# A selective scan and routed attention on one core: the loop over batches written out, softplus one step earlier

### What does this kernel compute?

```python
def layer1(x):                                   # x: layernorm of the input
    xp = einsum('bld,kd->blk', x, W_x)           # 64 + 16 + 16 columns: dt_lowrank, B, C
    dt = softplus(einsum('blr,dr->bld', xp[..., :64], W_dt) + b_dt)
    A = -exp(A_log)
    def step(h, inp):                            # over the 512 tokens
        h = exp(dt_t[:, :, None] * A) * h + dt_t[:, :, None] * B_t[:, None, :] * x_t[:, :, None]
        return h, einsum('bdn,bn->bd', h, C_t)
    return scan(step) + x * D_param
def layer2(x):                                   # x: layernorm of x + layer1
    rw = gating(x)                               # 16 experts, softmax over the chosen
    q, k, v = (sum_e rw[e] * (x @ proj[e]) for proj in (q_proj, k_proj, v_proj))
    attn = softmax(causal(q @ k.T / 8)) @ v
    return einsum('bted,edc->btc', attn[:, :, None, :] * rw[..., None], o_proj)
x = x + layer1(layernorm(x)); out = x + layer2(layernorm(x))
```

### What was edited?

The hardware loop goes: i = -1 to 18 are all written out, with constants in the waits. ScalarE runs the exponential and the logarithm of softplus in step 10, directly behind the absolute value and the copy of c, instead of at the end of step 11. VectorE adds max(z, 0) in step 11 instead of 12, ahead of the sums of experts 5 and 6. `dtp.0` and `dtp.1` are held until step 11, so the table deals the banks out in another order from step 11 to step 15: pt1, pt0 and the halves of experts 5, 6 and 7 go to banks 0; 1; 2, 3; 0, 1; 3, 0 instead of 0; 3; 0, 3; 0, 3; 1, 2.

```diff
-                 10: [("dtp.0", "prepare", 12), ("dtp.1", "prepare", 12), ("c", "prepare", n)]}.get(n, [])
+                 10: [("dtp.0", "prepare", 11), ("dtp.1", "prepare", 11), ("c", "prepare", n)]}.get(n, [])
...
         def iterations(eng, one):
 
-            for i in range(-1, 4):
-                one(i)
-            with eng.Fori(4, NB - 1) as i:
-                one(i)
-            for i in range(NB - 1, NB + 3):
+            for i in range(-1, NB + 3):
                 one(i)
...
                             empty(i, "c", c_next[:],
                                   shared("c")[:].rearrange("p (t k) -> p t k", t=T)[:, :, RANK + NS:LOW])
-                        if n == 11:
                             act.wait_ge(act_prep, step(ACT_PREP, "abs", b))
                             a.activation(sp[:], sp[:], ACT.Exp, scale=-1.0).then_inc(act_prep, 1)
                             act.wait_ge(act_prep, step(ACT_PREP, "exp", b))
...
-                    if "prepare" in on and n == 12:
+                    if "prepare" in on and n == 11:
                         b = i + 1
                         dve.wait_ge(act_prep, step(ACT_PREP, "softplus", b))
```

### Where does the old version spend its time?

One profiled execution on the slowest core, in us unless ns is written; L12 is line 12 of the kernel. 1 busy time (PEld: TensorE's weight loads), 2 busy tenths in 40 slices (PEclk: granted clock), 3 DMA queues, 4 the chain that ended last, 5 costly groups with the idle time before them and its releaser, 6 DMA issues.

```text
span 1672.5 us, 35104 instructions
## 1 busy us (share of the span) xinstructions
PE 1370.9 (82%) x11380; PEld 1194.2 (71%) x11380; DVE 1384.5 (83%) x3111; ACT 870.2 (52%) x1774; POOL 1139.3 (68%) x638
## 2 busy tenths in 40 slices
PE   2447678888889788888989888898988889898997
PEld 1336668777787778677777777777787777877885
DVE  3998988989889888888988988798898889889530
ACT  2656364655646375564646555363655646463211
POOL 3998577778778676777777777776777777675011
PEclk8557889999999999999999999899999999999997
DMA  4140303021311213031131303113130311210101
GB/s 167 69 178 30 137 1 140 27 115 40 140 40 63 115 38 125 15 139 39 54 124 38 134 7 139 39 62 116 38 128 13 139 39 68 97 39 2 39 1 38
DMA packets 40751, 124.20 MB, mean 74 GB/s; under 512 B 6145, under 2 KB 23746, under 8 KB 32194
## 3 DMA queue, kind: packets, MB, share of 16 engines
q1 hardware_dynamic: 40642, 123.03, 19.3%
HBM read 80.03 MB, written 8.91 MB: 53 GB/s over the span
## 4 chain that ended last, share of the span: by engine, by line
PE 37%; DVE 37%; issue 17%; ACT 5%; DVEq 2%; DMA 1%; POOL 1%; ACTq 0%; SPq 0%; POOLq 0%
PE mb L1118 15%; DVE h L877 14%; PE mb L1150 11%; DVE acc L923 7%; DVE y L903 6%; PE hT L1106 4%; PE mb L1222 2%; PE mb L1139 2%; ACT ytmp L602 1%; DVE x2a L903 1%; DVE st L829 1%; DVE st L833 1%; PE mb L1127 1%; ACT mixT L617 1%; DVE mx L1024 1%
## 5 line engine op out<-in xcount | busy, mean ns | idle before, releaser
L877 DVE TENSOR_TENSOR_SCAN h<-abar,v 128x512 f32<-128x512 f32 x512 | 620.1, 1215 | 35.3 <-issue 21.8
L591 ACT ACTIVATE abar<-dt,negA 128x512 f32<-128x512 f32 x480 | 332.1, 692 | 521.6 <-DVE h L877 521.6
L1118 PE MATMUL mb<-whi,xhi 128*128 128x192 f16 x2048 | 511.7, 250 | 80.3 <-DVE dt_next L1052 44.4
L486 POOL TENSOR_TENSOR v<-u,bb 128x1024 f32<-128x1024 f32 x224 | 529.7, 2368 | 8.3 <-DVE h L877 6.4
L1118 PE MATMUL mb<-whi,xlo 128*128 128x192 f16 x2048 | 511.3, 250 | 0.0
L1118 PE MATMUL mb<-wlo,xhi 128*128 128x192 f16 x2048 | 511.2, 250 | 0.0
L498 POOL TENSOR_TENSOR yside<-yside,ytmp 128x512 f32<-128x512 f32 x224 | 289.5, 1292 | 281.8 <-ACT ytmp L602 281.6
L1106 PE MATMUL hT<-ident,h 128*128 128x128 f32 x2048 | 305.4, 297 | 156.5 <-DVE h L877 154.8
L923 DVE SCALAR_TENSOR_TENSOR acc<-mb,rws,acc 128x192 f32<-128x192 f32 x896 | 316.9, 413 | 113.3 <-PE mb L1118 110.9
L1106 PEld LDWEIGHTS hT<-ident,h 128*128 128x128 f32 x2048 | 253.8, 154 | 194.3 <-DVE h L877 106.3
L1118 PEld LDWEIGHTS mb<-whi,xhi 128*128 128x128 f16 x2048 | 203.9, 100 | 94.6 <-DVE dt_next L1052 47.7
(11 more groups left out here) (134 smaller groups left out, 1390.0 us busy)
## 6 DMA issues: line engine op xcount, KB each, us to landing
bb<-b_rows SPq DMA_DIRECT2D x64, 1024.0 KB, 5.8
xt<-x_dram SPq DMA_DIRECT2D x16, 512.0 KB, 4.8
dt<-dt_next SPq DMA_DIRECT2D x16, 512.0 KB, 2.9
u<-u_next SPq DMA_DIRECT2D x16, 512.0 KB, 3.9
late<-x2a SPq DMA_DIRECT2D x16, 512.0 KB, 2.9
late<-late SPq DMA_DIRECT2D x16, 512.0 KB, 3.7
out_dram<-outt SPq DMA_DIRECT2D x16, 512.0 KB, 3.0
late<-Wqkv_dram SPq DMA_DIRECT2D x1, 3072.0 KB, 11.1
```

Of the source, the lines that this page charges most:

```text
L486: g.tensor_tensor(v[:, n % 4], src[:], bb[:, n, :].unsqueeze(1).broadcast_to([P, CH, L]), ALU.mult).then_inc(v_done, 1)
L591: a.activation(abar[half][:], src[:, half, :], ACT.Exp, scale=negA[:, half, n:n + 1]).then_inc(abar_done, 1)
L877: w.tensor_tensor_scan(h[:, n % 2, half, :], abar[half][:], v[:, n % 4, half, :], 0.0, ALU.mult, ALU.add).then_inc(scan_done, 1)
L1118: ins = m.matmul(dst, s[:, c, t * P:(t + 1) * P], wt[:, c, e * QKV:(e + 1) * QKV], start=j == 0, stop=j == len(parts) - 1)
```

### How fast was the old version?

| what | value |
|---|---|
| time, median of 3 runs | 1669.42 us (1667.54 to 1670.15) |
| the profiled execution's own time | 1674.72 us |
| its span in the profile | 1672.5 us |
| TensorE busy (matmul) | 1370.9 us, 82% |
| VectorE busy | 1384.5 us, 83% |
| ScalarE busy | 870.2 us, 52% |
| GpSimd busy | 1139.3 us, 68% |
| chain that ended last, by engine | PE 37%, DVE 37%, issue 17%, ACT 5% |
| mean granted TensorE clock | 0.921 of full speed |
| instructions executed | 35104 |
| instruction queues q8 and q14 | 34 and 75 packets, 0.56 and 0.61 MB |

### What was expected?

No engine is full in steady iterations: VectorE and TensorE wait for each other in turns, so a stall of either enters the time. 1669.4 - 26 (loop) - 17 (softplus) = 1626 us, range 1608 to 1650.

### Did it help?

The kernel now needs 2.8% less time.

The changed kernel takes 1620.82 us (median of four runs, 1617.94 to 1627.25) beside 1669.72 us of the kernel before: the ratio is 0.9715, with a 95% interval of 0.9685 to 0.9745. That is 48.9 us less. The profiled execution took 1617.94 us, its span is 1615.8 us.

What follows compares the result with a forecast made beforehand.

Steps and rivals of the forecast that it cites:

- the 43 us that were forecast: The prediction's two gains together: 26 us for writing out the loop and 17 us for moving softplus.
- The turn of the loop: VectorE idles 2.15 us before a scan at each of ten turns; writing out saves 26 us, between 21.5 and 32.
- the lower bound: Low end of the loop's gain, 21.5 us: ten VectorE idle times of 2.15 us each.
- The higher bound: High end of the loop's gain, 32 us: 97.3 us per iteration across ten turns against 94.1 without a turn.
- Softplus: Steps 11 and 12: of TensorE's 3.14 us wait before expert 7 about 1.3 is gained, 17 us in 13 iterations.
- the moved bank of pt0: Step 11: pt0 in dtp.0's bank, expert 5 in dtp.1's, so expert 5 waits for VectorE's sum, 1.3 us later.
- The other side: Straight-line fetch stalls equal the turns' and step 11 loses 1.3 us unreturned in 13 iterations: 1686 us; slower had chance 0.04.

### Why was the prediction right?

The prediction was 1626 us with a range of 1608 to 1650; the kernel takes 1620.8 us. The main cause of the 49 us is two waits taken off one chain: VectorE's stall at each turn of the loop, and TensorE's wait in step 12 for a bank that VectorE's sum frees. With the iterations written out alone the time fell by 18 to 25 us; with softplus moved alone, in the loop, by 11 to 18 us. By their ratios the two gave 36 us when each was alone, less than the 43 us that were forecast, and 48 together, more than that; that the forecast lies so near is partly luck.

**The turn of the loop, put at 26 us between 21.5 and 32: right, with the lower bound the better one.** The prediction took ten idle times of 2.15 us before a scan, for which the trace names no releaser, for the loop's turns. With the loop written out alone the kernel took 1642.8 us beside 1665.9, and the step in which they lay fell from 7.86 to 5.61 us. With a read of 2.29 us put on VectorE in the same place of ten written-out iterations it took 1668.2 us beside 1671.1 of the kernel before: the stall alone brings back about 18 of the 21.5 us. A small part of the loop's cost isn't the stall: steps 0, 1, 7 and 8 are 0.6 us longer in the loop than written out, and the added read doesn't lengthen them. The higher bound came from comparing iterations inside the one profiled execution, 1674.7 us long, some 5 us above the median.

The trace agrees with the Trainium skill (Runtime: NRT & Kernel Launch, Instruction fetch mechanics), which says that a taken branch whose target lies outside the window of fetched pages stalls until it is fetched, while straight-line code is fetched ahead: VectorE stalls for 2.00 to 2.30 us at a turn, and with the iterations written out no scan stalls so. At each of the ten stalls a packet of 8 KB of instructions starts on the queue q14, from 0.08 us before to 0.23 us behind the stall's start. One of them in the kernel before, the scan behind the stall and what the queue loaded from 672.6 to 672.9 us:

```profile
674.89 1.22 DVE L877 TENSOR_TENSOR_SCAN h<-abar,v 128x512 f32<-128x512 f32 x1 [2.23 <-issue]
...
q14 instruction: 1, 0.01, 9.1%
```

A packet takes 0.31 to 0.55 us, so what fills the rest of the stall stays open. No run here shows the window itself.

**Softplus, put at 17 us: the mechanism as predicted, the size between 15 and 26 us.** The prediction said that expert 7 finds its bank free, that step 11 takes over a wait, that expert 5 comes about 1.3 us later, and that about 1.3 of 3.14 us stay. The trace shows the wait in step 11 at 2.54 us; VectorE's first sum of expert 5 starts 5.56 us behind the start of scan 11 instead of 4.34; in iterations that stay at the full clock, steps 11 to 13 fall from 21.61 to 20.29 us, by the 1.3 us that were predicted: step 11 gets 1.19 us longer, steps 12 and 13 get 2.51 us shorter. The prediction gave no sum for its 1.3 us, so that they come out to the tenth is partly luck. The mean over nine iterations falls by more, from 22.51 to 20.64 us, 1.87 us for an iteration and about 24 us for 13. The 0.55 us between the two are TensorE's clock, which the prediction left out: before, it fell behind the wait of 3.14 us in five of the nine iterations, and steps 12 and 13 took 1.5 to 1.7 us longer there; in the changed kernel it fell in step 11 in two of the nine, which took 1.6 us longer. Alone, in the loop, the move gave 1650.7 beside 1665.9 us, 15 us; on top of the written-out iterations it gave about 26 us by the two ratios (0.9871 and 0.9715).

**Which part of the softplus move pays.** The earlier sum does. With exponential and logarithm in step 10 but the sum left in step 12, the kernel took 1675.1 us, 32 us more than with the iterations written out alone, because ScalarE's two copies for the attention now stood behind them and TensorE waited 2.7 instead of 1.4 us in step 11. Those 1.3 us make about 17 of the 32 in 13 iterations; the rest goes with TensorE's clock, which now fell in step 11 or 12 of each of the twelve iterations read. With the sum in step 11 and the banks dealt out as before, it took 1616.3 us, the changed kernel's time within the intervals, so the order of the banks plays no part. The prediction had named the moved bank of pt0 as what delays expert 5; ScalarE's order would have delayed it as much.

**The other side, fetch stalls in straight-line code: it didn't happen.** The scans' idle time fell from 35.3 to 8.8 us, and 8.1 of these are waits for GpSimd's products. In the changed kernel the trace names no releaser for 0.7 us of VectorE's waits and for none of those of TensorE's matmuls. Nor was step 11's delay lost with nothing given back: step 12 fell from 6.60 to 4.31 us.

**TensorE's clock, which the prediction left out.** In the changed kernel, iterations of the same work differ by 3.8 us with the granted clock. Two iterations of the trace by stretches (length, busy us and instructions of PE, PEld, DVE, ACT and POOL, then the granted clock, the DMA share and GB/s):

```profile
653.47:745.26 91.79, 80.33 (x714) 70.14 (x712) 84.47 (x193) 53.63 (x110) 70.67 (x40) 1.00 0.22 82
...
837.62:933.17 95.55, 84.88 (x714) 73.92 (x712) 84.48 (x193) 53.63 (x110) 70.62 (x40) 0.95 0.21 79
```

VectorE's busy time is the same in both; TensorE's is 4.55 us longer at 0.95. Before, the clock fell behind the turn, too: in the first 4 us below TensorE is busy for 0.94 us, because it waits for the scan that VectorE's stall delayed, and in the next it runs at a mean of 0.65 (same columns).

```profile
1355.70:1359.70 4.00, 0.94 (x9) 0.70 (x7) 2.33 (x4) 0.69 (x1) 4.00 (x3) 1.00 0.01 2
1359.70:1363.70 4.00, 2.89 (x13) 2.33 (x14) 4.00 (x11) 1.69 (x3) 2.56 (x2) 0.65 0.04 8
```

Of the ten iterations from 5 to 14, four ran at 1.00 after and none before (0.93 to 0.96).

**What stays open.** The two halves alone gave 21.5 and 14.7 us by their ratios, the whole 47.6, some 11 us more than their sum, and the intervals of the three ratios together allow for about 7. The kernel before took 1665.9 us beside the halves and 1669.7 beside the whole; reckoned from 1669.7 the halves give 27 and 19 us, and 3 us are left. In the traces the halves add up (32.3 and 24.2 us of the span beside 56.7 for both), so they don't show an extra effect. Why the traced execution of the kernel before is 5 to 9 us longer than its medians, and so all differences between traces larger than those between medians, isn't known. Nor was it settled how large the turn of a loop is in general: with two iterations in the body it still delayed the scan by 2.2 us, with stalls on TensorE and ScalarE as well, and the kernel took 1660.6 us.

### What carries over to other kernels?

Idle time that the trace puts down to nothing, once per turn, on an engine of the chain may be the loop's turn: multiply it by the turns (here 21.5 us, and writing out gave 18 to 25), and see whether instructions are loaded there. A price read from other iterations of one profiled execution can be too high, as 32 us was here. When a shared buffer is freed one step earlier, follow the wait to where it goes and count the step behind as well, because an engine that arrives in time there gains again. Work moved ahead in an in-order queue delays all that stood in front of it before; here it paid only together with the consumer that it was moved for, and cost 32 us without.

### What did the runs show of the hardware?

- A turn of the loop stalled VectorE for about 2.15 us (2.00 to 2.30), and at each of the ten stalls an 8 KB packet of instructions was loaded on q14. The Trainium skill (Advanced Engine Details and Errata, Control Flow Timing) gives about 108 ns for a compare-and-branch; the measurement decides for this body. No run shows the branch by itself.
- With twice the body per turn, TensorE stalled for 3.3 to 3.6 us and ScalarE for 2.1 to 2.4 us at the turn as well, in four turns of four, and q8 loaded 62 packets of instructions from 480 to 1340 us; with one iteration per turn TensorE's transposes there followed without a gap, and q8 loaded none.
- Waits of the same length on TensorE were followed by a fall of its clock in some iterations and not in others: behind 2.5 us in step 11 of the changed kernel in three iterations of twelve (a mean of 0.61 to 0.71 in the 4 us in which expert 5 begins; the step then takes 10.5 to 10.8 us instead of 9.2), behind 2.7 us in the same step with the banks as before in none of twelve.
